# FFN rows of a perceiver layer: gate and up of two rows issued ahead, rounding on VectorE alone, residuals as identity products

**Profile.** The page is one execution under the profiler, slowest core; times in us unless marked ns, Lnnn a source line. Parts: engine busy times, 40 slices in busy tenths (PEclk is TensorE's granted clock), DMA queues, the critical chain, the costliest instruction groups (busy, mean ns, idle before and its releaser), DMA issues. The chain is left out here.

```text
span 1335.8 us, 25035 instructions
## 1 busy us (share of the span) xinstructions
PE 1277.8 (96%) x9196; PEld 1105.1 (83%) x9196; DVE 889.6 (67%) x1433; ACT 868.0 (65%) x1701; POOL 964.9 (72%) x1127
## 2 busy tenths in 40 slices
PE   5899999999999999999999999999999999699977
PEld 5788888888888888888888888888888887567855
DVE  3666667666766686667666776677666767558655
ACT  3677667677667766776677767766777766446621
POOL 4877897789777976797778877888789775026433
PEclk9999999999999999999999999999999999899989
DMA  4010000000001010110000000000000003000000
GB/s 134 18 40 13 17 1 9 9 17 1 9 9 33 1 34 25 40 49 1 17 1 17 1 17 2 17 1 16 2 1 1 1 9 103 1 1 1 1 0 16
DMA packets 24904, 22.97 MB, mean 17 GB/s; under 512 B 4432, under 2 KB 24528, under 8 KB 24784
## 3 DMA queue, kind: packets, MB, share of 16 engines
q1 hardware_dynamic: 24784, 21.38, 5.3%
HBM read 20.85 MB, written 0.52 MB: 16 GB/s over the span
## 5 line engine op out<-in xcount | busy, mean ns | idle before, releaser
L684 ACT ACTIVATE pT_hi<-psT 128x512 fp32r<-128x512 f32 x512 | 293.3, 601 | 241.8 <-PE psT L437 238.7
L774 DVE TENSOR_TENSOR pT_lo<-psT,pT_hi 128x512 fp32r<-128x512 f32 x512 | 329.8, 685 | 101.9 <-ACT pT_hi L684 101.3
L768 DVE TENSOR_REDUCE negm<-psS 128x1 f32<-128x1024 f32 x256 | 311.4, 1217 | 20.5 <-PE psS L427 16.9
L336 POOL TENSOR_TENSOR kT<-kraw,khi 64x512 fp32r<-64x512 f32 x252 | 323.8, 1285 | 0.0
L647 ACT ACTIVATE prob<-psS,negm 128x1024 f32<-128x1024 f32 x256 | 285.5, 1115 | 1.0 <-DVE negm L768 1.0
L437 PEld LDWEIGHTS psT<-ident,prob 128*128 128x128 f32 x2048 | 229.4, 140 | 64.9 <-issue 36.5
L437 PE MATMUL psT<-ident,prob 128*128 128x128 f32 x2048 | 272.6, 276 | 3.8 <-DVE pT_lo L774 3.8
L453 PE MATMUL psO<-pT_hi,v 128*128 128x256 f32 x1024 | 268.8, 295 | 2.9 <-DVE pT_lo L774 1.2
L454 PE MATMUL psO<-pT_lo,v 128*128 128x256 f32 x1024 | 256.9, 282 | 0.0
L453 PEld LDWEIGHTS psO<-pT_hi,v 128*128 128x128 f32 x1024 | 194.8, 190 | 5.3 <-DVE pT_lo L774 2.9
L427 PE MATMUL psS<-kT,q_hi 64*128 64x512 f32 x1024 | 194.7, 416 | 3.4 <-ACT prob L647 2.0
(11 more groups left out here) (247 smaller groups left out, 1679.0 us busy)
## 6 DMA issues: line engine op xcount, KB each, us to landing
cst<-in_ctx_dram SPq DMA_DIRECT2D x12, 512.0 KB, 3.8
wraw<-in_L_xattn_Wk_dram SPq DMA_DIRECT2D x8, 256.0 KB, 2.6
wraw<-in_L_xattn_Wv_dram SPq DMA_DIRECT2D x8, 256.0 KB, 2.6
wraw<-in_L_xattn_Wq_dram SPq DMA_DIRECT2D x8, 256.0 KB, 2.8
wo<-in_L_xattn_Wo_dram SPq DMA_DIRECT2D x8, 256.0 KB, 2.7
oT<-in_ctx_dram SPq DMA_DIRECT2D x2, 512.0 KB, 5.3
prob<-in_ctx_dram SPq DMA_DIRECT2D x2, 512.0 KB, 4.6
ff_wdn<-in_L_ffn_w_down_dram SPq DMA_DIRECT2D x1, 704.0 KB, 6.7
```

The costliest lines, as they stand in the source:

```text
L336: pool.tensor_tensor(kT[half, m // 2 % KRING, h, 1, :], raw[own, :], khi[own, :].bitcast(F32), ALU.subtract).then_inc(k_split, 1)
L684: act.activation(pT_hi[:, i % PRING, :], psT[:, t % 2, :], ACT.Copy).then_inc(ph_ok, 1)
L768: dve.tensor_reduce(negm[:, g % 2, h, qt, c:c + 1], psS[:, qt, :], AX.X, ALU.max, negate=True)\
L774: dve.tensor_tensor(pT_lo[:, i % PRING, :], psT[:, t % 2, :], pT_hi[:, i % PRING, :].bitcast(F32), ALU.subtract).then_inc(pl_ok, 1)
```

**Timings so far.**

| | before |
|---|---|
| median of 3 runs | 1334.76 us (1332.93 to 1335.08) |
| the profiled execution: its time / its span | 1337.51 / 1335.8 us |
| TensorE busy / VectorE / ScalarE / GpSimd, whole span | 96% / 67% / 65% / 72% |
| 1200 to 1240 us (loop): TensorE / VectorE / ScalarE / GpSimd | 36.80 / 34.03 / 24.71 / 24.92 us of 40 |
| 1272 to 1301 us (first half of the FFN) | 20.98 / 17.27 / 5.50 / 10.28 us of 29, clock 0.89 |
| 1301 to 1336 us (second half) | 27.17 / 19.45 / 4.12 / 12.28 us of 35, clock 0.89 |

**Reference program.**

```python
def fp4_quant_dequant(x):
    xb = x.reshape(shape[:-1] + (shape[-1] // BLOCK, BLOCK))
    scale = jnp.max(jnp.abs(xb), axis=-1, keepdims=True) / 6.0
    scale = jnp.maximum(scale, jnp.float32(1e-12))
    idx = jnp.searchsorted(_MID, jnp.abs(xb / scale))
    q = _GRID[idx] * jnp.sign(xb / scale) * scale
    return q.reshape(shape)
...
    x = x + _L0_xattn_ref(_layernorm(x), ctx_1024, ctx_1024, ...)
    x = x + _L0_attn_ref(_layernorm(x), ...)         # 16 heads of 16, decayed scores
    x = x + _L0_ffn_ref(_layernorm(x), ...)          # fp4_linear(silu(gate) * up, w_down)
    return x
```

**Patch.**

- The weight chunks come every three units instead of four (WEIGHT_AT), their turns with them; the last chunk ends at unit 18 instead of 23.
- From the fourth head on ScalarE instead of VectorE makes the masked copy of q.
- The residual after attention and after the FFN is added in PSUM as a product of an identity with y; ScalarE copies the sum out, where VectorE added it.
- The first input half keeps a rounding shared with GpSimd: the multiply by 1/scale and the last three steps are GpSimd's, over the full width. All other rounding is done on VectorE over the full width, as one chain with one signal; only the closing multiply of hidden rows 0 to 2 is GpSimd's.
- The root of the second half's variance is taken by ScalarE (Sqrt) and a reciprocal, instead of fourteen small operations on GpSimd.
- Gate and up have signals of their own; gate of row 0 goes to other banks. Gate and up of rows 2 and 3 both stand ahead of w_down of row 1. Hidden rows have three buffers. The second half of the last turned row is copied out by VectorE beside ScalarE.
- The idle products ahead of the last row go away; four stand ahead of the turn of row 0.

```diff
@@ -964,8 +964,10 @@
     CHUNKS = 6
     OPS = 10
     NG = 12
-    CHUNK_AT = (0, 4, 8, 12, 16, 20)
-    ROUND_X, ROUND_H = (0, 2), (1, 3, 4, 5)
+    WEIGHT_AT = {0: (0, 1, 3), 1: (2, 4, 6), 2: (5, 7, 9), 3: (8, 10, 12), 4: (11, 13, 15), 5: (14, 16, 18)}
+    TURN_AT = (7, 10, 13, 16, 19, 22)
+    OWN_OPS = ((0,), (1, 2, 3), (5, 6))
+    CHAIN_X, CHAIN_H = 1, (0, 2, 3, 4)
     rows_of = lambda j: min(P, F - j * P)
 
...
+        hh = tile("ff_h", [P, 3, F])
         hT = tile("ff_hT", [P, 2, FT, P])
...
         psX = psP
+        psG0 = psP[:, :, :].rearrange("p a b -> p (a b)")
...
-        def rounded(idx):
-
-            return 10 * (idx + 1), 4 * (idx + 1)
-
...
+        def weight_ops(u):
+
+            return [(c, op) for c in range(CHUNKS) for i in range(3) if WEIGHT_AT[c][i] == u for op in OWN_OPS[i]]
+
+        wq_at = {}
+        for u in range(U):
+            for key in weight_ops(u):
+                wq_at[key] = len(wq_at) + 1
+
+        def chain_end(idx):
+
+
+            return 9 * (idx + 1) + (idx >= CHAIN_X) + (idx >= CHAIN_H[R - 1])
+
+        def ninths_needed(idx):
+
+            return CHAIN_H.index(idx - 2) + 1 if idx - 2 in CHAIN_H else 0
 
         def input_rows(half):
...
-            root_of(0)
-            round_rest(ROUND_X[0], input_rows(0))
-            round_rest(ROUND_H[0], hh[:, 0, :])
-            root_of(1)
-            round_rest(ROUND_X[1], input_rows(1))
-            for r in range(1, R):
-                round_rest(ROUND_H[r], hh[:, r % 2, :])
+            root_of_first()
+            src = input_rows(0)
+            width = src.shape[1]
+            nb = width // BLOCK
+            wide = lambda t: t[:, 0, 0:nb].unsqueeze(2).to_broadcast([P, nb, BLOCK])
+            a, m = wa[:, 0, 0:width], wm[:, 0, 0:width]
+            pool.wait_ge(first_v, 4)
+            pool.tensor_tensor(blocks(a), blocks(src), wide(wrs), ALU.mult).then_inc(first_p, 1)
+            pool.wait_ge(first_v, 6)
+            pool.tensor_tensor(a, a, m, ALU.add).then_inc(first_p, 1)
+            pool.wait_ge(first_p, 2)
+            pool.tensor_tensor(a, a, m, ALU.subtract).then_inc(first_p, 1)
+            pool.wait_ge(first_p, 3)
+            pool.tensor_tensor(blocks(src), blocks(a), wide(wamax), ALU.mult).then_inc(first_p, 1)
+
+            for r in range(R - 1):
+                i = (CHAIN_H[r] + 1) % 2
+                nb = F // BLOCK
+                pool.wait_ge(chain, chain_end(CHAIN_H[r]))
+                pool.tensor_tensor(blocks(hh[:, r % 3, :]), blocks(wa[:, i, 0:F]),
+                                   wamax[:, i, 0:nb].unsqueeze(2).to_broadcast([P, nb, BLOCK]), ALU.mult).then_inc(ninth, 1)
 
...
                 if b == 0:
-                    pe.wait_ge(qm_ok, h + 1)
+                    if h < 3:
+                        pe.wait_ge(qm_ok, h + 1)
+                    else:
...
                     for kt in range(KT):
-                        last = mm(psO[:, b, qt, :], oT[:, kt, r * P:(r + 1) * P], w[:, 3, kt, :],
-                                  start=(kt == 0), stop=(kt == KT - 1))
+                        mm(psO[:, b, qt, :], oT[:, kt, r * P:(r + 1) * P], w[:, 3, kt, :], start=(kt == 0), stop=False)
+                    last = mm(psO[:, b, qt, :], ident[:, :], y[:, r, :], start=False, stop=True)
...
-            def gate_up(r):
+            def gate(r):
+                if r == 0:
+                    pe.wait_ge(wt_ok, NG)
+                    into_f(r, 0, psG0).then_inc(gate_ps, 1)
+                else:
+                    pe.wait_ge(pT_ok, U)
+                    pe.wait_ge(eg_ok, r)
+                    into_f(r, 0, psG).then_inc(gate_ps, 1)
+
+            def up(r):
+                pe.wait_ge(top_ok, 2 * U)
                 pe.wait_ge(gu_free, r)
-                into_f(r, 0, psG)
-                into_f(r, 1, psU).then_inc(gu_ps, 1)
-
-            def down(r):
-                by_v, by_p = rounded(ROUND_H[r])
-                pe.wait_ge(round_v, by_v)
-                pe.wait_ge(round_p, by_p)
+                into_f(r, 1, psU).then_inc(up_ps, 1)
+
+            def turn_h(r):
+                if r < R - 1:
+                    pe.wait_ge(ninth, r + 1)
+                else:
+                    pe.wait_ge(chain, chain_end(CHAIN_H[r]))
                 for half in range(2):
                     if r >= 1:
                         pe.wait_ge(hT_ok, 2 * (r - 1) + half + 1)
                     for j in range(FH * half, FH * half + FH):
                         last = pe.transpose(psX[0:rows_of(j), half, (j % FH) * P:(j % FH + 1) * P],
-                                            hh[:, r % 2, j * P:j * P + rows_of(j)], ident[:, :])
+                                            hh[:, r % 3, j * P:j * P + rows_of(j)], ident[:, :])
                     last.then_inc(hT_ps, 1)
-                pe.wait_ge(hT_ok, 2 * r + 2)
-                pe.wait_ge(xt_ok, min(r, 1) + 1)
+
+            def residual(r):
+                pe.wait_ge(x1_ok, r // 2 + 1)
+                pe.wait_ge(xt_ok, r % 2 + 1)
                 if r >= 2:
                     pe.wait_ge(res_ok, r - 1)
-                for j in range(FT):
-                    last = mm(psD[:, r % 2, 0, :], hT[0:rows_of(j), r % 2, j, :], wdT[0:rows_of(j), j, :],
-                              start=(j == 0), stop=(j == FT - 1))
+                mm(psD[:, r % 2, 0, :], ident[:, :], y[:, r, :], start=True, stop=False)
+
+            def down(r):
+                for half in range(2):
+                    if r == R - 1 and half == 1:
+                        pe.wait_ge(hT_more, 1)
+                    else:
+                        pe.wait_ge(hT_ok, 2 * r + half + 1)
+                    for j in range(FH * half, FH * half + FH):
+                        last = mm(psD[:, r % 2, 0, :], hT[0:rows_of(j), r % 2, j, :], wdT[0:rows_of(j), j, :],
+                                  start=False, stop=(j == FT - 1))
                 last.then_inc(d_ps, 1)
 
...
                 if i == 3:
                     idle(psO[:, 1, 0, :], 4)
-                if i == U + 1:
-                    pe.wait_ge(wt_ok, NG)
-                    pe.wait_ge(top_ok, 2 * U)
-                    into_f(0, 1, psU)
                 if i >= 3:
                     values(i - 3)
 
-            pe.wait_ge(pT_ok, U)
-            into_f(0, 0, psG).then_inc(gu_ps, 1)
+            gate(0)
             turn_o(1)
+            up(0)
             project_o(1)
-            gate_up(1)
+            gate(1)
+            up(1)
+            residual(0)
+            pe.wait_ge(x1_ok, 2)
+            idle(psO[:, 1, 0, :], 4)
+            turn_h(0)
             down(0)
             turn_xq(1)
-            gate_up(2)
+            residual(2)
+            gate(2)
+            up(2)
+            gate(3)
+            up(3)
+            turn_h(1)
+            residual(1)
             down(1)
-            gate_up(3)
+            turn_h(2)
             down(2)
-            pe.wait_ge(eg_ok, R)
-            idle(psT[:, 0, 0, :], 5)
+            turn_h(3)
+            residual(3)
             down(3)
 
...
+            def output_out(b):
+                act.wait_ge(out_ps, b + 1)
+                act.activation(y[:, QT * b:QT * b + QT, :], psO[:, b, :, :], ACT.Copy).then_inc(x1_ok, 1)
+
+            def result_out(r):
+                act.wait_ge(d_ps, r + 1)
+                act.activation(res[:, r, :], psD[:, r % 2, 0, :], ACT.Copy).then_inc(res_ok, 1)
+
...
+            def gate_out(r):
+                act.wait_ge(gate_ps, r + 1)
+                if r >= 2:
+                    act.wait_ge(gu_free, r - 1)
+                act.activation(eg[:, r % 2, :], (psG if r else psG0)[:, 0:F], ACT.Silu).then_inc(eg_ok, 1)
+
+            def hidden_out(n):
+                act.wait_ge(hT_ps, 2 * n + 1)
+                if n >= 2:
+                    act.wait_ge(d_ps, n - 1)
+                act.activation(hT[:, n % 2, 0:FH, :].rearrange("p a b -> p (a b)"), psX[:, 0, 0:FH * P],
+                               ACT.Copy).then_inc(hT_ok, 1)
+                if n < R - 1:
+                    act.wait_ge(hT_ps, 2 * n + 2)
+                    act.activation(hT[:, n % 2, FH:FT - 1, :].rearrange("p a b -> p (a b)"),
+                                   psX[:, 1, 0:(FH - 1) * P], ACT.Copy)
+                    act.activation(hT[0:LASTF, n % 2, FT - 1, :], psX[0:LASTF, 1, (FH - 1) * P:FH * P],
+                                   ACT.Copy).then_inc(hT_ok, 1)
+
+            def second_root():
+                act.wait_ge(fstat_ok, 8)
+                act.activation(sd[:, 2:4], mv[:, 2:4, 1], ACT.Sqrt, bias=epst[:, 0:1]).then_inc(fsd_ok, 1)
 
             for u in range(U + 2):
...
                     act.activation(pT[:, n % 2, :, :], psT[:, n % 2, :, :], ACT.Copy).then_inc(pT_ok, 1)
+                if u + 3 < H:
+                    act.activation(qm[:, u + 3, :], qT[:, (u + 3) // HPT, :], ACT.Copy,
+                                   scale=hm[:, (u + 3) % HPT:(u + 3) % HPT + 1]).then_inc(qm_more, 1)
```

(209 more changed lines are left out.)

7 lines of the change are left out of this document (1 added, 6 removed).

**Effect.** New time over old: 0.9897, so faster.

| | before | after |
|---|---|---|
| median (lowest to highest) | 1333.97 us (1332.93 to 1335.08, 4 runs) | 1321.35 us (1320.55 to 1324.31, 4 runs) |
| ratio of the runs, 95% interval | | 0.9897 (0.9874 to 0.992) |
| span of the profiled execution | 1335.8 us | 1322.6 us |

The kernel is 1.0% faster, inside the range and 0.9 us from the forecast. In the traces the span is 13.2 us shorter.

A forecast was written before the change was run, and what follows sets the result against it. In the last 64 us every engine was taken to wait for serial rounding on VectorE and GpSimd. Gains of 2.3 + 3 (attention loop) + 9 (tail) = 14 us off 1334.8 gave 1320.5 us, range 1311 to 1329.

The forecast's parts named there:

- The tail's sum: First hidden product to end of last rounding: VectorE's 34 us plus 3 makes 37, 9 less than before.
- 3 us of waits: Tail: 3 us added for GpSimd's closing multiplies and for gate and up of row 2 at the lower clock.
- The case against the forecast: GpSimd holds VectorE 0.6 us more per loop unit to the 18th, 2 per tail row; TensorE waits: 1339 us; slower 0.06.
- The wait for the root: Attention loop: VectorE's wait for GpSimd's reciprocal root should go as weight chunks end five units earlier, about 2.3 us.
- The other 3 us: Attention loop: thirteen masked copies of q move to ScalarE, with GpSimd packed more tightly; counted as 3 us gained.
- The identity products with y: Residuals as identity products were claimed to lie beside the chain; no time was counted for them.
- the end stays: After the last rounding: last w_down product takes 4.75 us after an idle TensorE, then copy and store; no gain.

**Why the prediction was right, and where some of its terms were not.**

**Main cause.** The kernel is 1.0% faster because the FFN's tail became one VectorE chain that waits for little: from the first hidden product to the end of the last rounding it takes 37.4 us instead of 46.4. VectorE's busy time in it hardly changed (35.2 us before, 33.9 after); its idle time fell from 11.2 us to 3.5. Three parts of the change make that: the second half's root on ScalarE, the rounding on VectorE alone, and gate and up of row 3 ahead of row 1's w_down product. They answer to the waits of the kernel before: 2.5 us for the root on GpSimd, 2.6 for GpSimd's part of the roundings, 4.3 for gate and up of rows 2 and 3. With all three put back, and everything else of the change left in, the stretch took 45.1 us and the kernel 0.9999 of the time before (0.9984 to 1.0014). Not all of that ratio is the three parts': 4.8 us of that run's longer span lie ahead of the tail, 3.8 of them in the loop, where the granted clock fell twice (0.55 and 0.57 over some 4 us each, 1.00 in the changed kernel); without these falls I estimate 0.997. The remaining 1.3 us of the stretch belong to what was left in (own signals for gate and up, three buffers, residuals in PSUM); these were not tried apart.

**The tail's sum.** It was forecast at 34 us of VectorE's own work from the rows, and 3 us of waits: 37. The trace has 33.9 us busy and 37.4 in all. Of the 33.9 some 1.1 are a hold by GpSimd: normalizing the second input took 1.83 us, 0.73 before, beside a closing multiply of GpSimd of 1.39 us. So the split was nearer 33 and 4.6, of which 1.7 is the wait for gate and up of row 2. The case against the forecast had GpSimd's full-width operations hold VectorE by 2 us in each row; only this one hold showed. Adding up the operations of the one engine that would carry the chain, row by row, was the step that carried the forecast.

**What each part is worth.** Putting back the root alone lengthened the way to the second input by 3.2 us, and the stretch by 1.5; the sharing alone 1.9; the order alone 2.5. The sum, 5.9, is less than the 7.7 of all three together. The difference is the clock: with the root put back gate of row 2 took 2.60 us, in the changed kernel 4.30 and with all three back 3.96, so that 1.7 us of the root's 3.2 is hidden; at the lower clock it would cost 3.2 and the three 7.6, an estimate. With the order put back that gate took 2.60 us too, but there the chain runs by row 1's closing multiply, turn and product, and the gate does not set it. In the time all three cost more than in the stretch (ratios up by 0.0057, 0.0078 and 0.0072, that is 8 to 10 us). With the sharing and the order 2.2 us of this lie behind the stretch, where the last product then ran at the lower clock (4.72 and 4.28 us against 3.03); the rest the traced executions do not show. That VectorE alone is not slower than two engines is seen in one row: 6.88 us shared before, 6.63 alone, and shared the row was finished only when GpSimd's part was, 0.5 us later; GpSimd's three eighths and the hand-overs cost as much as they took off.

**The loop.** The wait for the root (2.4 us in the loop; the 2.5 of the rows was the tail's) was forecast to go and to give 2.3 us. The unit in which it stood took 4.76 us before and 2.65 after: 2.1, nearly right, though 1.0 us of the wait is left. The other 3 us (masked copies on ScalarE, tighter weight chunks) were over-sized: units 0 to 22 gave 2.0. Even these are not shown to be the change's: in the traced execution of the kernel before the clock fell in this stretch (0.59 from 1196 to 1200 us, the scores of a unit 1.98 us instead of 1.11), in the changed kernel it did not, and with all three parts put back each such fall cost about 2 us. The identity products with y were forecast to lie beside the chain; the unit of the first output projection, which now holds them and a turn of a weight chunk, lost 1.2 (4.02 to 5.20 us). The loop as a whole gave 3.2 and not 5.3.

**What the forecast missed on both sides.** It counted nothing for the time between the loop and the first hidden product; that grew by 3.1 us, since gate of row 0 ran at the lower clock (4.51 us against 2.48) and up stands behind it instead of inside the loop. And it said that the end stays, with the last w_down product at 4.75 us after an idle TensorE; it ran at the full clock in 2.88, VectorE and ScalarE shared its copies, and the end took 6.7 us instead of 9.4. With the three parts put back 1.8 of these 2.7 us returned. A further 1.4 us lie ahead of the loop in code that the change leaves alone: four products of the first projection took 3.58 us before and 1.93 after, by the clock again (0.51 and 1.00 from 1170 to 1172 us). So -14 was right to a microsecond as a sum of -9.0 (right), -3.2 (forecast -5.3), and +3.1, -2.7 and -1.4 (forecast 0), which nearly cancel. The tail was forecast by its mechanism; that the total came so close is luck.

**What stays open.** Why the clock falls at the loop's end in the changed kernel and not before, and why it falls inside the loop in some executions. Moving up of row 0 back into the loop did not show it, because ScalarE's copy of the input had moved as well; in the traced execution, one of the two longest of six, that stretch took 18.6 us. What the loop's changes are worth without the clock's falls is open too.

**What to carry to other kernels.**

Where two engines share a short serial chain, add up what the one engine would need alone, from the rows, and set that against the chain's length: here one engine's 35 us of busy time stood in 46.4 us, and waits for the other engines were the difference. Then look on the other engine for what still stands between two links (here gate and up of the last row behind another row's product), since a chain gains only as far as its inputs are ahead of it. And price a group of matmuls that stands on the chain at both clocks: four such places moved by 1.6 to 2 us each, in both directions, and one of them (gate of row 2, 2.60 or 4.30 us) behind the same work and the same idle times.

**What the hardware showed.**

GpSimd can hold a VectorE operation until its own ends: a negation of 128x2 takes 0.17 us alone and 1.51 beside a GpSimd operation that ends 0.02 us before it. The Trainium skill, "SBUF — State Buffer", section "SBUF: two separate sides", describes the port pair that these two engines share as a lock: a GpSimd operation and certain VectorE operations (those in a two-port mode, or with two inputs in SBUF) exclude each other for a whole instruction. By that rule, the trace agrees: the end of the small operation follows the end of the large one. Not every VectorE operation is held: in the changed kernel the hidden product and the row reduction of row 3 took their usual 0.88 and 0.89 us beside a GpSimd multiply of 1.39.

TensorE's clock cost and gave more than most edits. Gate of row 2 took 4.30 us in the changed kernel and 2.60 with the root or the order put back, which hid 1.7 us of what the root lost. With all three parts put back the clock fell twice in a loop that no edit touches, and the loop lost 3.8 us. With up of row 0 moved, TensorE was busy without a gap from 1270 to 1282 us and the granted clock was 0.50, its lower level of 1.2 GHz, throughout. The Trainium skill, "TensorE: Matmul & The Clock Gate", section "What's actually happening", says that the low level is the default and that activity lifts it. The trace agrees only in part: the level did rise under work (0.93 from 1282 to 1288 us), but 12 us of work without a gap had passed at the low level before.
